# Scaled context written over the broadcast 1/l, with row sums and scaling one and two steps earlier

**Profile.** One profiled execution on the slowest core, in us unless ns is written; L12 is line 12 of the kernel. 1 busy time (PEld: TensorE's weight loads), 2 busy tenths in 40 slices (PEclk: granted clock), 3 DMA queues, 4 the chain that ended last, 5 costly groups with the idle time before them and its releaser, 6 DMA issues.

```text
span 2371.1 us, 35204 instructions; the slowest of 8 cores (2341.5 to 2371.1 us)
## 1 busy us (share of the span) xinstructions
PE 2150.1 (91%) x12672; PEld 1209.8 (51%) x12672; DVE 861.2 (36%) x1757; ACT 473.2 (20%) x720; POOL 62.6 (3%) x122
## 2 busy tenths in 40 slices
PE   6898965899999989999889969999998999999798
PEld 2377754565666656666544434444444544444343
DVE  0000343333334333434356634222225443333255
ACT  0000333233333333333345520000002400000000
POOL 2000000000000000000000000000000000000000
PEclk9999987899999999999999989999999999999999
DMA  9987644545455454536145287776768657676678
GB/s 153 171 150 131 116 89 85 112 89 112 89 99 103 94 108 81 119 75 121 43 87 151 66 164 169 163 166 156 164 128 208 156 147 161 156 159 159 128 244 256
DMA packets 89880, 315.99 MB, mean 133 GB/s; under 512 B 14448, under 2 KB 14704, under 8 KB 76528
## 3 DMA queue, kind: packets, MB, share of 16 engines
q0 software_dynamic: 16992, 181.46, 44.5%
q1 hardware_dynamic: 49680, 90.33, 12.4%
q10 hardware_dynamic: 23040, 41.95, 5.1%
HBM read 446.79 MB, written 48.37 MB: 209 GB/s over the span
## 4 chain that ended last, share of the span: by engine, by line
PE 69%; DMA 22%; DVE 3%; ACT 3%; issue 3%; POOL 0%; another core or an unknown queue 0%; DVEq 0%; ACTq 0%; SPq 0%; POOLq 0%
PE pf L490 11%; PE ps L698 11%; PE ps L634 10%; DMA cxsc<-arena 10%; PE pf L515 8%; PE pf L698 8%; PE pf L634 7%; DMA arena<-xs 3%; DMA arena<-linv 3%; PE pf L504 3%; PE pc L596 2%; DMA arena<-wqa 2%; DMA linv<-arena 2%; PE ps L559 2%; PE pc L595 1%
## 5 line engine op out<-in xcount | busy, mean ns | idle before, releaser
L490 PE MATMUL pf<-arena 128*128 128x512 bf16 x1792 | 420.3, 380 | 2.5 <-ACT arena L716 2.5
L698 PE MATMUL ps<-arena 128*128 128x512 bf16 x1216 | 273.0, 382 | 16.5 <-DMA arena<-wb 16.5
L760 ACT ACTIVATE arena<-ps 128x1024 bf16<-128x1024 f32 (+7 forms) x256 | 214.8, 839 | 342.5 <-PE ps L559 337.3
L842 DVE TENSOR_TENSOR arena<-arena 128x64 bf16<-128x64 bf16 x256 | 49.0, 191 | 636.3 <-ACT arena L760 636.1
L490 PEld LDWEIGHTS pf<-arena 128*128 128x128 bf16 x1792 | 174.4, 98 | 192.3 <-issue 5.2
L634 PE MATMUL ps<-arena 128*128 128x512 bf16 x1216 | 270.9, 380 | 0.0
L515 PE MATMUL pf<-arena 128*128 128x256 bf16 x2048 | 260.7, 287 | 1.7
L504 PE MATMUL pf<-arena 128*128 128x256 bf16 x2048 | 248.0, 278 | 12.3 <-DMA arena<-xs 12.3
L515 PEld LDWEIGHTS pf<-arena 128*128 128x128 bf16 x2048 | 209.2, 103 | 46.7 <-issue 8.7
L504 PEld LDWEIGHTS pf<-arena 128*128 128x128 bf16 x2048 | 202.8, 100 | 58.4 <-issue 14.7
L862 DVE TENSOR_TENSOR arena<-arena 128x960 f32<-128x960 f32 (+6 forms) x224 | 214.6, 958 | 1.4 <-DVE arena L842 1.0
(11 more groups left out here) (80 smaller groups left out, 1580.0 us busy)
## 6 DMA issues: line engine op xcount, KB each, us to landing
arena<-xs POOLq DMA_DIRECT2D x32, 2048.0 KB, 16.9
arena<-wb POOLq DMA_DIRECT2D x32, 2048.0 KB, 23.6
arena<-wqb POOLq DMA_DIRECT2D x28, 1024.0 KB, 9.4
arena<-r1sc SPq DMA_DIRECT2D x96, 256.0 KB, 4.2
arena<-linv SPq DMA_DIRECT2D x32, 512.0 KB, 9.3
arena<-xr SPq DMA_DIRECT2D x64, 256.0 KB, 4.5
out<-arena ACTq DMA_DIRECT2D x64, 256.0 KB, 4.4
r1sc<-arena ACTq DMA_DIRECT2D x48, 256.0 KB, 4.7
```

The lines of the kernel that those rows point to most:

```text
L490: mm = t.matmul(bank, w[:, kc * 128:(kc + 1) * 128], xm[:, kc * TOK + hf * 512:kc * TOK + (hf + 1) * 512], start=(kc == 0), stop=(kc == DC ...
L698: mm = t.matmul(bank, ctx[:, kc * TOK + tt * 128:kc * TOK + (tt + 1) * 128], wb[hb % 4][:, (kc % 16) * OBW:(kc % 16 + 1) * OBW], start=(kc ...
L760: sc.activation(e[:, lo:1024], slot[:, lo:1024], AF.Exp, bias=ebias, scale=EXP_SCALE).then_inc(SM["ac_x"], 1)
L842: v.tensor_tensor(e[:, lo:lo + 64], e[:, lo:lo + 64], mask, ALU.min).then_inc(SM["dv_mk"], 1)
```

**Old kernel.**

| what | value |
|---|---|
| time, median of 3 runs | 2377.11 us |
| the profiled execution's own time | 2372.66 us |
| span of the profiled execution, slowest core | 2371.1 us (cores: 2341.5 to 2371.1) |
| TensorE matmul busy | 2150.1 us (91%) |
| VectorE busy | 861.2 us (36%) |
| ScalarE busy | 473.2 us (20%) |
| mean granted TensorE clock of the cores | 0.961 to 0.969 of full speed |
| chain that ended last | TensorE 69%, DMA 22% (of it `cxsc<-arena` 10%, `arena<-linv` 3%, `linv<-arena` 2%) |

**Task.**

```
q = jnp.dot(x, Wq);  k, v = split(jnp.dot(x, Wkv))
weights = softmax(where(causal, -inf, q k^T) * (1.0 / HD ** 0.5))
ctx = weights v
x = _layernorm(x + jnp.dot(ctx, Wo) + bo)
base = jnp.einsum('bsd,od->bso', x, W) + bias
x = _layernorm(x + base + lora_out)
```

**Change tried.** The scaled context of the first 24 heads is written over `rb`, the broadcast 1/l, and stored from there. ScalarE's copy into `cf` therefore no longer waits for the store; instead, the load of the next `rb` waits for it. The row sums (and the reciprocal) move from behind step index 5 to behind step index 4, the scaling from step index 11 to step index 9.

```diff
-RS = 5
-NM = 11
+RS = 4
+NM = 9
@@
-    cfb = vbf(OFF_CF, TOK)
+    rbb = vbf(OFF_RB, TOK)
     rb = vf32(OFF_RB, TOK)
@@ prog_sync
                 if J >= 1:
                     sy.wait_ge(SM["dv_cx"], J)
+                    sy.wait_ge(SM["cxo"], 16 * min(J, 24))
                 sy.dma_start(out=rb, in_=d_linv[J:J + 1, :].broadcast_to([128, TOK])).then_inc(SM["rbd"], 16)
                 if J < 24:
                     sy.wait_ge(SM["dv_cx"], J + 1)
-                    sy.dma_start(out=d_cx[J], in_=cfb).then_inc(SM["cxo"], 16)
+                    sy.dma_start(out=d_cx[J], in_=rbb).then_inc(SM["cxo"], 16)
@@ context(J)
                 if J >= 1:
                     sc.wait_ge(SM["dv_cx"], J)
-                    if J - 1 < 24:
-                        sc.wait_ge(SM["cxo"], 16 * J)
                 sc.copy(cf, pc).then_inc(SM["ac_cf"], 1)
@@ normalize(J)
                 if J < 24:
-                    v.tensor_tensor(cfb, cf, rb, ALU.mult).then_inc(SM["dv_cx"], 1)
+                    v.tensor_tensor(rbb, cf, rb, ALU.mult).then_inc(SM["dv_cx"], 1)
```

**Predicted.** The attention stage was taken as bound by TensorE, except for one wait per head on the context copy behind the store. Gains of 110 and 25 us, less 20 us, net 115 us: 2262 us, 8 times in 10 between 2232 and 2300.

**Effect.** The kernel now needs 5.4% less time.

| kernel | median us | ratio to before, 95% interval |
|---|---|---|
| before, timed beside it | 2391.14 | |
| after | 2260.48 | 0.9459 [0.9339, 0.958] |

Some 5.4% faster. The ratio leaves out one slow run on either side (2446.89 and 2607.97 us), which the medians contain. Against the 2377.11 us from which the forecast counted, the kernel is 116.6 us faster. From the page of the kernel after: span, busy time, the TensorE clock granted in 40 slices of the span, and the chain that ended last.

The account below looks back on a forecast made before the run.

Parts of the forecast that it names:

- The part of TensorE's wait for the copy that belongs to the store: At each head's context copy out of PSUM: 110 us of TensorE's 119.7 us wait would go, the rest being boundaries without a store.
- The slow step behind each wait: TensorE's matmuls after each long wait run slower for a step: up to 1.6 us a head, about 25 us over 22 heads.
- late broadcasts of 1/l: Reciprocal to multiply, five steps instead of six: loses 4 us in each of four early heads, 4 us in the last heads.
- The strongest way to the other side: Late broadcast holds VectorE's masks every head: 24 heads lose 240 us against 135 gained, end near 2480 us; slower: 0.02.

**Why the prediction was right.**

The forecast was 2262 us and the time 2260.48 us. The main cause of the gain is that ScalarE's copy of a head's context no longer waits for the store of the previous head's scaled context. With the buffer change alone the kernel took 2254.86 us against 2370.35; with the same buffer and only that wait put back, 2373.61 us.

- The part of TensorE's wait for the copy that belongs to the store was put at 110 us of 119.7. The wait fell to 18.0 us, so it was 101.7 us.
- The slow step behind each wait was put at 25 us. TensorE's busy time for the same matmuls fell by 25.1 us between the slowest cores, from 2150.1 to 2125.0; on core 3 taken by itself it fell by 29.3 us. After a wait the granted clock was low: before the change it averaged 0.73 in the 6 us behind a wait of 13.50 us and 1.00 in the next 6 us, and 0.73 is a mix of TensorE's levels of 1.2 and 2.4 GHz. The Trainium skill, "TensorE: Matmul & The Clock Gate", section "Part 1: The HAM clock gate", has those two levels, the lower after idleness; the trace agrees with the 0.73 behind the wait.
- 20 us were to be given back by late broadcasts of 1/l: 16 in the four early heads, whose steps are short (2 us), and 4 in the last heads. The early heads lost less: two of them took 23.8 and 23.5 us from store to store and a third, with the same kind of filler matmuls, 30.9, so about 7 us. There a store of 1/l, 4 KB, took 11.32 us to land, and that made the broadcast late. The last heads lost 8.4 us between the slowest cores, but this differs by core: each core compared with itself, from 2.7 us gained to 7.9 us lost. Here the forecast had the mechanism right and the split wrong. TensorE's new wait for masks is 30.6 us, but its longest, 17.1 us in the last head, takes the place of a wait of 13.9 us before, for the same late broadcast, and is mostly no new loss.
- Not in the forecast: on the slowest core the part of the span behind the last head's scaling took 956.0 us instead of 945.5. The other seven cores of that execution took 940.1 to 947.3 us for it, as before (936.6 to 948.2), so it is that core's own; why it was slower there is open.
- The strongest way to the other side was that the broadcast, which must now wait for the store, comes late in every head. It came late for VectorE in 5 of 32 heads. The store has seven steps to land before the broadcast wants the buffer.

That forecast and median are 1.5 us apart is partly luck. The wait was put some 8 us too high and the loss some 5 us too high, which offset each other in part, and the gain itself is not known to 1.5 us: it is 116.6 us against the median that the forecast counted from, 130.7 us against the one timed beside it, and from 101.5 to 136.4 us for the eight cores, each compared with itself in the two profiled executions.

What the forecast did not see is that either part of the change suffices. It gave the gain to the buffer and named the two earlier steps only in passing. The earlier steps alone, with the old buffer and the old wait, took 2266.99 us, ratio 0.9547, against 0.9494 for the buffer alone and 0.9459 for both, with intervals that overlap; no order among the three is shown. In a later head the two steps are about 6 us, more than the some 5 us by which the store was late (landed 8.8 us after its issue, with the copy ready at 4.2 us). In an early head they are only 4 us against ScalarE's wait of 12.4 us or more. But they let the store be issued 1.4 us ahead of the 2 MB input load instead of 1.0 us behind it, and it then landed within 5.6 us instead of 15.6 us. The earlier steps also bring a cost, which their gain covers: TensorE waited for VectorE's masks 30.6 us with both parts, 26.0 us with the earlier steps alone and 1.5 us with the buffer change alone. With the buffer change alone a late broadcast cost something else, one stop of 20.6 us on the slowest core.

**What to carry to other kernels.**

A result that is written over its own source, and then stored from there, keeps the source's buffer busy until the store has landed; count that landing into the buffer's next use, or write over the operand that is wanted last. When two parts of a change could each remove the same wait, their gains do not add: run each alone before crediting either. A transfer's duration read from a trace holds for the order of issues in that trace only.

**What the runs showed of the hardware.**

The same 256 KB store took 15.6 us when issued 1.0 us behind a 2 MB load on another engine's queue, and at most 5.6 us when issued 1.4 us ahead of it. The median landing of all 24 stores was 8.8 us before, 3.6 us after and 2.0 us with the earlier steps alone; of the 512 KB broadcasts 9.3, 3.8 and 5.9 us. With the buffer change alone they were 9.8 and 11.2 us, longer than before, and yet that kernel took 2254.86 us: where the copy does not wait for the store, a later landing did not show in the time. The bytes were the same in all four. The DMA listings (KB each, median us to landing), before and then after:

```profile
arena<-linv SPq DMA_DIRECT2D x32, 512.0 KB, 9.3
...
cxsc<-arena SPq DMA_DIRECT2D x24, 256.0 KB, 8.8
```

```profile
arena<-linv SPq DMA_DIRECT2D x32, 512.0 KB, 3.8
...
cxsc<-arena SPq DMA_DIRECT2D x24, 256.0 KB, 3.6
```

The Trainium skill, "DMA: Bandwidth & Descriptors", section "Issuing engines are not separate DMA queues", says that transfers issued by different engines run on the same 16 DMA engines and interleave. The trace is in line with this: the store from SyncE's queue took 15.6 us while the load from GpSimd's was under way. No run here took the load away, so that the load is the cause is read from the order of issues and not tested by itself.
